# A 384-column matmul of the experts' second product issued as two of 192 columns

**Profiler page.** How to read it: one execution, slowest core, us unless ns; L and a number is a source line. 1 busy time by engine, 2 the same in 40 slices (tenths; PEclk the granted TensorE clock), 3 DMA queues, 4 the chain that set the end, 5 groups by cost and what they waited for, 6 DMA issues and landing times. The chain is left out here.

```text
span 913.9 us, 17124 instructions
## 1 busy us (share of the span) xinstructions
PE 716.1 (78%) x4943; PEld 664.4 (73%) x4944; DVE 498.6 (55%) x1472; ACT 438.3 (48%) x853; POOL 435.1 (48%) x457
## 2 busy tenths in 40 slices
PE   2738069988888888889898318999997899999960
PEld 2317048887887777788887218999997899999950
DVE  1434034765555555555553236888789666556520
ACT  1323045655555445445551016777775566665630
POOL 7760122244444444444332343777776575665543
PEclk9559557998888888888885559999999999999985
DMA  8731220111111111111100011333332333434327
GB/s 217 179 84 75 89 62 14 44 46 40 42 42 42 42 42 42 42 42 42 33 21 22 20 38 38 62 61 57 61 61 44 55 65 75 79 72 84 56 44 138
DMA packets 60016, 55.08 MB, mean 60 GB/s; under 512 B 24232, under 2 KB 51311, under 8 KB 59967
## 3 DMA queue, kind: packets, MB, share of 16 engines
q0 software_dynamic: 19840, 23.53, 15.2%
q1 hardware_dynamic: 35647, 27.76, 11.3%
q10 hardware_dynamic: 4480, 3.21, 1.1%
HBM read 32.52 MB, written 25.10 MB: 63 GB/s over the span
## 5 line engine op out<-in xcount | busy, mean ns | idle before, releaser
L1141 POOL DMA_INDIRECT result<-e_y,e_tag x78 | 138.4, 1774 | 94.7 <-DVE e_y L1471 82.8
L1200 PE MATMUL e_yp<-x_w2s,e_hh 128*128 x468 | 140.9, 367 | 2.0 <-DVE e_y L1471 2.0
L585 PE MATMUL a_ab<-a_values,a_masked 128*128 (+1 forms) x768 | 114.7, 299 | 30.7 <-DVE a_masked L865 30.7
L585 PEld LDWEIGHTS a_ab<-a_values,a_masked 128*128 128x128 f32 x768 | 108.6, 217 | 39.7 <-issue 39.0
L1464 DVE TENSOR_TENSOR e_hl<-e_hid,e_hh 128x512 fp32r<-128x512 f32 x117 | 80.3, 691 | 87.7 <-ACT e_hh L1266 86.1
L1258 ACT ACTIVATE e_hid<-e_hidden,e_b 128x256 f32<-128x256 f32 x234 | 101.2, 474 | 52.1 <-PE e_hidden L1187 33.5
L1201 PE MATMUL e_yp<-x_w2s,e_hl 128*128 x468 | 118.2, 253 | 0.0
L1266 ACT CAST e_hh<-e_hid 128x512 fp32r<-128x512 f32 x117 | 72.4, 621 | 61.8 <-PE e_yp L1201 59.2
L1129 POOL DMA_INDIRECT e_x<-x_dram,e_tag x78 | 82.3, 1055 | 38.4 <-issue 23.6
L482 POOL TENSOR_SCALAR a_var_eps_rstd_ready<-a_mv 128x2 f32<-128x2 f32 x32 | 7.0, 220 | 180.5 <-DVE a_mv L822 180.5
L1200 PEld LDWEIGHTS e_yp<-x_w2s,e_hh 128*128 128x128 f32 x468 | 88.8, 190 | 2.3 <-issue 2.2
(11 more groups left out here) (252 smaller groups left out, 1650.0 us busy)
## 6 DMA issues: line engine op xcount, KB each, us to landing
a_raw<-in_ew SPq DMA_DIRECT2D x16, 288.0 KB
t_hs<-in_ew SPq DMA_DIRECT2D x8, 384.0 KB
t_hs<-in_ew SPq DMA_DIRECT2D x16, 192.0 KB
h_dram<-t_hs SPq DMA_DIRECT2D x4, 768.0 KB, 5.3
a_hb<-h_dram SPq DMA_DIRECT2D x16, 192.0 KB, 2.4
result<-a_hb SPq DMA_DIRECT2D x16, 192.0 KB, 2.0
x_dram<-a_att SPq DMA_DIRECT2D x16, 192.0 KB
spec_dram<-e_space ACTq DMA_DIRECT2D x16, 192.0 KB
```

The lines of the kernel that those rows point to most:

```text
L585: last = pe.matmul(beside(o + r * VW), masked[n % 2][:, r], own_and_zeros.unsqueeze(1).broadcast_to([P, 2, 2, VW]), start=n == 0 and r == ...
L1141: pool.indirect_dma_start(out=out, in_=y[:, j], in_offset=None, out_offset=bass.IndirectOffsetOnAxis(ap=tag[:, i % 8, j, 0:1].bitcast(U32) ...
L1200: pe.matmul(Y[:, j, 0:2 * D], hh[:, f, c], w(f, 2 * D), start=f == 0, stop=False, skip_group_check=True)
```

**Starting point.**

| what | value |
| --- | --- |
| time, median of 3 runs | 920.02 us (919.82 to 921.38) |
| the profiled execution's own time | 915.58 us |
| its span in the profile | 913.9 us |
| TensorE matmuls (PE) busy | 716.1 us, 78%, 4943 instructions |
| TensorE weight loads (PEld) busy | 664.4 us, 73%, 4944 instructions |
| VectorE (DVE) busy | 498.6 us, 55% |
| ScalarE (ACT) busy | 438.3 us, 48% |
| GpSimd (POOL) busy | 435.1 us, 48% |
| wide matmul, L1200 | 468, mean 367 ns |
| narrow matmul, L1201 | 468, mean 253 ns |

**Reference program.**

```python
h = jax.nn.gelu(jnp.einsum('bnd,edf->bnef', x, w1) + b1)     # d 192, f 768
y = jnp.einsum('bnef,efd->bned', h, w2) + b2
ffn_out = jnp.einsum('bne,bned->bnd', comb, y)               # comb: 2 of 8 experts
```

**Patch.** The 384-column matmul is issued as two matmuls of 192 columns with the same stationary tile `hh[:, f, c]`, the first over the weights' high columns, the second over their low columns, into the two halves of the same PSUM region. `w(f, n)` now gives the 192 columns that begin at column n. The first matmul of a tile still starts the bank; the new one doesn't.

```diff
-                w = lambda f, n: w2s[:, bass.ds(e, 1), f, 0:n].rearrange("p e d -> p (e d)")
+                w = lambda f, n: w2s[:, bass.ds(e, 1), f, n:n + D].rearrange("p e d -> p (e d)")
                 for f in range(FT):
                     if f % 2 == 0:
                         pe.wait_ge(s["hid_high"], 3 * i + f // 2 + 1)
                         pe.wait_ge(s["hid_low"], 3 * i + f // 2 + 1)
                     for j in range(2):
                         c = slice(j * P, (j + 1) * P)
-                        pe.matmul(Y[:, j, 0:2 * D], hh[:, f, c], w(f, 2 * D), start=f == 0, stop=False, skip_group_check=True)
-                        last = pe.matmul(Y[:, j, 0:D], hl[:, f, c], w(f, D), start=False, stop=False, skip_group_check=True)
+                        pe.matmul(Y[:, j, 0:D], hh[:, f, c], w(f, 0), start=f == 0, stop=False, skip_group_check=True)
+                        pe.matmul(Y[:, j, D:2 * D], hh[:, f, c], w(f, D), start=False, stop=False, skip_group_check=True)
+                        last = pe.matmul(Y[:, j, 0:D], hl[:, f, c], w(f, 0), start=False, stop=False, skip_group_check=True)
```

**Estimate beforehand.** TensorE was taken to bound the experts' part. 26 us for 468 added matmuls (30 at 0.118 us steps), less some 2 us of waits, plus a little sequencer work, was summed to about +27 us: 947 us, range 938 to 956.

**After the run.** The kernel now needs 1.9% more time.

The kernel became slower: 936.1 us against 919.9 us, medians of ten runs each, ratio 1.0191 with a 95% interval of 1.0143 to 1.0240, that is 13 to 22 us. Runs of one kernel spread over as much as the change is worth (before 913.0 to 930.1 us, after 931.4 to 946.6 us), so the stages are compared in the traces.

A forecast was written before the change was run, and what follows sets the result against it.

The forecast's parts named there:

- The floor: Second product: any matmul with a weight load takes at least about 0.115 us, hidden by a wide neighbour, not by three narrow ones.
- That TensorE sets the pace: Experts' part: TensorE is busy 49.57 of 50 us, so a longer second product goes nearly whole into the end.
- the term for the added matmul: Second product: a triple takes 0.345 us against a pair's 0.29, 0.055 us more, 26 us over 468 pairs.
- the 2 us for waits: Experts' part: the longer second product should soak up some 2 us of the DVE waits.
- steps of 0.118 us: Second product: if each matmul's step were 0.118 us, the added time would be 30 us instead of 26.
- register work on the sequencer: Second product: a second register-based address for each f may cost TensorE's sequencer a little; no separate size given.
- The strongest case for a gain: Second product: 0.09 us truly prices 192 columns, a triple takes 0.27 us, 9 us gained, 911 us; faster by over 0.2%: 0.07.

**Why the size of the forecast was wrong and its mechanism right.**

**The cause of the slowdown is the extra weight load.** In each of the 468 pairs (a wide matmul of 384 streamed columns and a narrow one of 192) the change streams the same columns in three matmuls instead of two, and the third brings a load of its own. Without the split, a pair costs 0.174 us for the stream of 384 columns and 0.111 us for the load that goes on under the narrow matmul, 0.285 us; it measured 0.287. Split, it costs three loads of 0.111 to 0.112 us; the triple measured 0.335 us. The difference, 0.048 us, times 468 is 22 us; the second product grew by 22.7 us in the traces, the experts' part by 19.5 us, and the kernel by 1.9% (13 to 22 us).

**It was shown by changing load and stream apart.** With 64 instead of 128 stationary columns and the same 192 streamed, the split kernel's step fell from 0.111 to 0.089 us and the second product of a tile from 4.08 to 3.40 us. With the stationary columns kept and half of the streamed ones taken from two of three matmuls, a triple stayed at 0.335 us, a tile at 4.04 us and the kernel at 939 us, against 936 us for the split alone. And with short loads in both, split against whole differed by 0.13 us a tile instead of 0.58.

**The floor was to be read from the trace before.** In the attention stage, matmuls that stream 128 columns over a stationary tile of 96 columns (lines L598 and L605) have a step of 0.083 to 0.086 us. Those that stream 45 columns over 128 stationary ones (L678) have one of 0.111 us: the smaller stream has the longer step. The transposes of x (L1169), 128 streamed over 128 stationary, have one of 0.109 us. The timeline of the kernel before shows the first two kinds; each row is a run of matmuls, its start to the next row's start divided by its count:

```profile
305.20 0.98 PE L678 MATMUL a_misc<-a_w_gate,a_att_t 96*128 96x45 f32 x8
306.00 0.72 PE L561 MATMUL a_s<-a_qb_t,a_kf_t 96*128 96x256 f32 x4
...
307.37 0.70 PE L598 MATMUL a_fb<-ident,a_split 128*96 128x128 f32 x6
307.92 0.67 PE L605 MATMUL a_fa<-ident,a_split 128*96 128x128 f32 x6
308.48 1.10 PE L585 MATMUL a_ab<-a_values,a_masked 128*128 x8
```

(306.00 - 305.20) / 8 = 0.10 us, (307.92 - 307.37) / 6 = 0.09 us. The first steps of a row blur these means; one by one, six of the eight steps at L678 are 0.111 to 0.112 us, and five of the six at L598 are 0.083 to 0.086 us. The granted clock is 1.00 in both. The Trainium skill, "TensorE: Matmul & The Clock Gate", section "LDWEIGHTS (loading the stationary operand)", says that a load's time goes with the number of stationary columns, columns / 1.2 in ns; as an estimate by that page, 107 ns for 128 columns and 80 ns for 96. By that the trace agrees: 0.109 to 0.111 us and 0.083 to 0.086 us. It does so at the higher clock alone: at the lower one 128 columns took 0.213 us, and there the measurement decides.

**That TensorE sets the pace held.** Of the 22.7 us that were added to its second product, 19.5 us arrived in the length of the experts' part. It is busy for 50.00 us of a 50 us window after, as it was for 49.57 us before, at a granted clock of 1.00 in both.

**The step that failed is the size of the term for the added matmul.** The forecast put a triple at 0.345 us and a pair at 0.29 us, 0.055 us more, 26 us over 468 pairs. Measured are 0.335 and 0.287 us, 0.048 us more, 22 us. The 0.345 was three times 0.115 us, half of the 0.23 us between the starts 663.41 and 663.64 around the two bias matmuls of one tile. The timeline prints starts to 0.01 us; in the trace these two steps are 0.111 and 0.113 us, 0.224 in all, and the median step between bias matmuls over all tiles is 0.111 us. So a rounding of 0.003 us per load was tripled and multiplied by 468, which is some 4 us of the kernel; the pair's own rounding, 0.29 for 0.287, gave 1 us back. Ten pairs or triples in a row give the price to 0.001 us.

**The sum was rounded up besides.** 26 us less the 2 us for waits is 24 us, not the 27 us that was added to 920. The 3 us on top were room for steps of 0.118 us (30 us in all) and for register work on the sequencer, and neither came.

**The waits took back more than the 2 us that were allowed for.** TensorE's waits in the experts' part fell from 19.7 to 16.2 us: two waits for the low part of x (2.0 us) vanished, others shrank. The part as a whole grew by 3.2 us less than the second product, 19.5 instead of 22.7 us.

**What this leaves.** 920 + 22.7 - 3.2 is 939.5 us, inside the stated 938 to 956. The median came to 936.1 us. The remaining 3 us lie within the scatter of the runs, as the interval of 13 to 22 us holds the 19.5 us, and no run here gives them a cause.

**The register work that was allowed for isn't seen.** The split adds 234 address computations of 46 ns on TensorE's sequencer, but the step into the matmul that needs a new address (L1200 to L1201, 0.112 us) is as long to within 0.001 us as the one into a matmul that doesn't (L1201 to L1202, 0.111 us).

**The strongest case for a gain, that the 0.09 us before the next wide matmul is the true price of 192 columns, was wrong.** The start-to-start time of the narrow matmul was short only because its wide neighbour's step, 0.198 us, was longer than its stream of 0.174 us. With short loads 192 columns do take 0.089 us; behind full ones their median step was 0.111 us.

**What to carry to other kernels.**

Price a TensorE instruction by the longer of two times, its own stream and the load of the next stationary tile: here, at the higher clock, about 0.11 us for 128 stationary columns, which some 240 streamed columns would cover (an estimate from 0.089 us for 192 and 0.118 us for 256). Splitting a wide matmul into pieces below that width adds loads to the path, and joining two narrow ones over the same stationary tile takes them off, which is the change of this case read backwards; using the same tile twice does not, since each matmul here loaded it anew. Take prices from a whole period of the pattern, not from one start to the next, and carry them to the third decimal when they are multiplied by hundreds.

**What was not expected of the hardware.**

The load slows with TensorE's clock. In the last tile, behind a wait of TensorE of 2.0 us, the granted clock had fallen to its lower level of 1.2 GHz (0.50 in the window). It need not: in the unsplit kernel with 64 stationary columns the last tile came behind a wait of 2.0 us as well, and the granted clock stayed at 1.00. The window and the timeline of the kernel before, then the timeline of the kernel after, and then that of the split kernel with 64 stationary columns:

```profile
879.00:881.50 2.50, 2.50 (x11) 2.50 (x11) 0.00 (x0) 0.00 (x0) 2.19 (x2) 0.50 0.35 38
```

```profile
879.44 0.57 PE L1200 MATMUL e_yp<-x_w2s,e_hh 128*128 x1
879.81 0.36 PE L1201 MATMUL e_yp<-x_w2s,e_hl 128*128 x1
879.97 0.57 PE L1200 MATMUL e_yp<-x_w2s,e_hh 128*128 x1
```

```profile
903.51 0.41 PE L1200 MATMUL e_yp<-x_w2s,e_hh 128*128 x1
903.73 0.41 PE L1201 MATMUL e_yp<-x_w2s,e_hh 128*128 x1
903.94 0.41 PE L1202 MATMUL e_yp<-x_w2s,e_hl 128*128 x1
904.15 0.41 PE L1200 MATMUL e_yp<-x_w2s,e_hh 128*128 x1
```

```profile
900.26 0.36 PE L1201 MATMUL e_yp<-x_w2s,e_hh 128*64 x1
...
900.74 0.36 PE L1201 MATMUL e_yp<-x_w2s,e_hh 128*64 x1
```

A pair takes 0.53 us and a triple 0.64 us, 0.213 us for each load-bound matmul, nearly twice the 0.111 us of the higher clock. With short loads a triple takes 0.48 us, 0.160 us for a stream of 192 columns. The account of the higher clock holds here too: twice 0.160 us for the stream of 384 columns (an estimate from that row) and 0.213 us for the load under the narrow matmul make 0.533 us, which is what the pair takes. At the higher clock a streamed column costs (0.174 - 0.089) / 192 = 0.00044 us, some 6% more than one column per cycle of 2.4 GHz would be; why, no run tells.
